# Attention with stacked high and low keys, and the context as one sweep in the following head

## The chip, the core and the metric

The kernel runs on one core of a Trainium2 chip. Its engines work side by side, each through its own instructions in their order, and wait for one another by semaphores: TensorE (PE) multiplies matrices into PSUM, VectorE (DVE) and ScalarE (ACT) work on vectors and read PSUM, GpSimd (POOL) works on vectors in SBUF, and SyncE (SP) issues transfers. The metric is the device time of one execution in microseconds.

## The reference, cut to what matters

Four batches of 512 tokens attend to 1601 context rows each, in 16 heads; a mixture of experts follows, which the change leaves as it is. `x` is normalized, and kv and the queries get rotary factors.

```python
q_hk = (hidden_q @ Wq.T).reshape(Bv, Sv, H, K)
q_big = jnp.einsum('bshk,hkq->bshq', q_hk, w_kc_q)          # 128 -> 384, then rope
q_r = jnp.einsum('bshq,hqr->bhsr', q_big, W_qr)             # 384 -> 64
k_r = jnp.einsum('bld,hdr->bhlr', kv_r, W_kr)               # 128 -> 64
scores = jnp.einsum('bhsr,bhlr->bhsl', q_r, k_r)
attn = jax.nn.softmax(scores, axis=-1)
ctx_c = jnp.einsum('bhsl,bld->bhsd', attn, kv_r)
ctx_lat = jnp.einsum('bhsd,hkd->bhsk', ctx_c, w_kc_kv)
return ctx @ Wo.T
```

## The kernel before, in words

**High and low.** TensorE takes operands in a short float format (fp32r), so every operand is kept as a pair: `hi` on ScalarE copies a tile to the short format, and `low` on VectorE or GpSimd takes the rest, tile minus high. `split_product` makes a product of three matmuls, high by high, high by low and low by high.

**Folds.** In batch 0 two pairs of weights are multiplied on the chip and kept in DRAM: W_qr with W_kr (`fold_score`, stored to `g_scratch`) and w_kc_kv with Wo (`fold_output`). So the scores are the product of a 128-row query qc with kvT, the turned kv itself, for every head.

**A head** goes through four stages t, one for each tile of 128 queries. In each stage TensorE makes four chunks of scores (402 keys each, `scores`), and after each chunk it turns (transposes) a group of the exponentials of the stage before (`turn`). VectorE takes the maximum of each chunk, then nmax; ScalarE takes the four exponentials, with nmax as bias. Between them ScalarE takes the high and VectorE the low of each turned group (`turn_hi`, `turn_lo`), into eT. There are two turn banks, so a turn waits for the low of the group two before it. `scores` of stage t+1 waits for the exponential of the same chunk of stage t, since both use one bank.

**Behind the four chunks** of each stage other work stands in TensorE's order: for the next head chain_a (x by Wq), chain_b in three parts (with the rope on VectorE behind each, `chain_rope`) and chain_c (qc); for the head before, the output products (`project`, added to x1 by `add_output`); and the context, eT by kv. The context is made in two halves of 256 queries, each in three parts of 13 matmuls: half 0 at the ends of stages 2 and 3 of its own head and of stage 0 of the next, half 1 in stage 1 of the next.

**Around.** `batches` and `heads_of` set the loops; `Place.has(d)` says whether head h+d exists. A batch has a prologue (norm, turned x and kv, the chains of head 0), 16 heads and a drain in which the last head's context and outputs end. item_bank is the one bank for the chains. SP's queue loads weights some heads ahead, each load waiting until its place is free.

## Time and profile before

| what | value |
|---|---|
| time, median of 3 runs | 2880.59 us (2879.26 to 2883.45) |
| span of the profiled execution (first to last instruction) | 2876.9 us, so the runs lie 2.4 to 6.6 us above it |
| PE busy | 2734.5 us, 95% of the span, 16308 matmuls |
| DVE busy | 2094.3 us, 73% |
| ACT busy | 1702.7 us, 59% |
| POOL busy | 812.1 us, 28% |
| mean granted clock of TensorE | 0.982 of full speed |

A busy share says how much of the span an engine had an instruction running, not that the instruction was as fast as it can be, nor that the end hung on it. The granted clock is the share of full speed (2.4 GHz) that the chip gave TensorE.

### The profile page before, as it was taken

The page shows a single profiled execution, that of the slowest core. Times are in us where ns is not written, and L with a number is a line of the kernel's source. Part 1 is how long each engine was busy: PE and PEld are TensorE (multiplying, and loading weights), DVE is VectorE, ACT ScalarE, POOL GpSimd, SP SyncE. Part 2 cuts the span into 40 slices and gives each one's busy share as a digit, 9 for nine tenths or more (in the row PEclk, how much of TensorE's full clock was granted, in tenths as well). Part 3 has the DMA queues.
Part 4 walks back from the last instruction along what each step waited for, and adds up shares of the span by engine and source line. Part 5 has one row for each costly group of instructions (what it writes and reads, how often), then busy time and mean ns, then how long its engine had stood idle before and what let it go on. Part 6 is the DMA issues. An engine that isn't in the chain of part 4 may idle for free. (4 is left out here: it accounts for less than half of the span.)

```text
span 2876.9 us, 50846 instructions
## 1 busy us (share of the span) xinstructions
PE 2734.5 (95%) x16308; PEld 2344.0 (81%) x16308; DVE 2094.3 (73%) x4258; ACT 1702.7 (59%) x4063; POOL 812.1 (28%) x632
## 2 busy tenths in 40 slices
PE   5999999988999999979999999799999997999997
PEld 4888888877888888858888888588888886788886
DVE  6777777776777777767777777677777776767765
ACT  4666666655666666646666666466666666434443
POOL 2333333322333333123333332233333330111111
PEclk9999999999999999989999999899999999999999
DMA  3111111020000000110100001100000005001000
GB/s 103 39 39 38 38 38 35 26 72 30 27 26 26 26 26 22 44 42 27 32 26 26 26 26 46 39 28 26 26 26 26 26 13 202 20 28 33 29 26 26
DMA packets 58217, 106.08 MB, mean 37 GB/s; under 512 B 6404, under 2 KB 29192, under 8 KB 56456
## 3 DMA queue, kind: packets, MB, share of 16 engines
q1 hardware_dynamic: 54984, 92.26, 10.0%
q0 software_dynamic: 2560, 8.39, 0.9%
q10 hardware_dynamic: 576, 4.19, 0.4%
q8 instruction: 54, 0.88, 0.1%
q14 instruction: 43, 0.35, 0.0%
HBM read 89.09 MB, written 15.73 MB: 36 GB/s over the span
## 5 line engine op out<-in xcount | busy, mean ns | idle before, releaser
L594 ACT ACTIVATE eT_hi<-turn_bank 128x512 fp32r<-128x512 f32 (+1 forms) x1024 | 528.9, 518 | 393.2 <-PE turn_bank L444 373.3
L726 DVE TENSOR_TENSOR eT_lo<-turn_bank,eT_hi 128x512 fp32r<-128x512 f32 (+1 forms) x1024 | 596.0, 583 | 76.4 <-ACT eT_hi L594 76.4
L658 ACT ACTIVATE e<-score_bank,nmax 128x402 f32<-128x402 f32 (+1 forms) x1024 | 595.1, 598 | 91.3 <-DVE nmax L844 84.3
L837 DVE TENSOR_REDUCE mx<-score_bank 128x1 f32<-128x402 f32 (+1 forms) x1024 | 578.5, 566 | 57.6 <-PE score_bank L391 57.6
L444 PE MATMUL turn_bank<-ident,e 128*128 128x128 f32 (+1 forms) x3328 | 547.8, 278 | 15.6 <-DVE eT_lo L726 12.3
L444 PEld LDWEIGHTS turn_bank<-ident,e 128*128 128x128 f32 (+1 forms) x3328 | 395.3, 140 | 147.0 <-issue 67.6
L389 PE MATMUL score_bank<-kvT_hi,qc_hi 128*128 128x402 f32 (+1 forms) x1024 | 420.3, 410 | 8.3 <-DVE qc_lo L726 5.2
L391 PE MATMUL score_bank<-kvT_hi,qc_lo 128*128 128x402 f32 (+1 forms) x1024 | 354.0, 346 | 0.0
L390 PE MATMUL score_bank<-kvT_lo,qc_hi 128*128 128x402 f32 (+1 forms) x1024 | 353.4, 345 | 0.0
L336 POOL TENSOR_TENSOR wo_lo<-wo_in,wo_hi 128x512 fp32r<-128x512 f32 x64 | 83.9, 1311 | 809.2 <-ACT wo_hi L594 809.2
L336 POOL TENSOR_TENSOR qr_lo<-straight,qr_hi 128x512 fp32r<-128x512 f32 x188 | 240.6, 1294 | 249.3 <-ACT qr_hi L594 249.3
L336 POOL TENSOR_TENSOR wr_lo<-wr_in,wr_hi 128x768 fp32r<-128x768 f32 x64 | 117.8, 1841 | 475.7 <-ACT wr_hi L594 475.7
L351 POOL TENSOR_TENSOR straight<-straight,turned_q 128x512 f32<-128x512 f32 x180 | 229.5, 1289 | 4.6
L473 PEld LDWEIGHTS ctx_bank<-eT_hi,kvl_hi 128*128 128x128 f32 (+1 forms) x1664 | 210.9, 188 | 19.5 <-DVE eT_lo L726 4.6
L473 PE MATMUL ctx_bank<-eT_hi,kvl_hi 128*128 128x256 f32 (+1 forms) x1664 | 218.4, 281 | 5.8 <-DVE ctxT_lo L726 2.9
L473 PE MATMUL ctx_bank<-eT_hi,kvl_lo 128*128 128x256 f32 (+1 forms) x1664 | 221.1, 283 | 0.0
L1123 ACT ACTIVATE hid<-hid 128x512 f32<-128x512 f32 x128 | 80.7, 635 | 231.6 <-DVE hid L1232 231.4
L473 PE MATMUL ctx_bank<-eT_lo,kvl_hi 128*128 128x256 f32 (+1 forms) x1664 | 216.4, 280 | 0.0
L473 PEld LDWEIGHTS ctx_bank<-eT_lo,kvl_hi 128*128 128x128 f32 (+1 forms) x1664 | 209.2, 188 | 5.0
L658 ACT ACTIVATION_READ_ACCUMULATOR e<-score_bank,nmax 128x1 f32 x1024 | 211.8, 207 | 0.0
L473 PEld LDWEIGHTS ctx_bank<-eT_hi,kvl_lo 128*128 128x128 f32 (+1 forms) x1664 | 207.6, 188 | 4.6
L1045 PE MATMUL hid_bank<-ew_hi,zT_hi 128*128 128x512 f32 x512 | 208.0, 406 | 2.7 <-DVE kept_ew L1162 2.7
(165 smaller groups left out, 5026.9 us busy)
## 6 DMA issues: line engine op xcount, KB each, us to landing
wq_in<-in_w_first SPq DMA_DIRECT2D x64, 256.0 KB, 2.6
wr_in<-in_w_first SPq DMA_DIRECT2D x64, 192.0 KB, 2.4
wo_in<-wo_scratch SPq DMA_DIRECT2D x48, 256.0 KB, 2.7
wr_in<-g_scratch SPq DMA_DIRECT2D x48, 192.0 KB, 2.4
early_ew<-in_expert_w SPq DMA_DIRECT2D x8, 1024.0 KB, 16.1
fold_in<-in_w_fold SPq DMA_DIRECT2D x16, 320.0 KB, 3.1
x_next<-in_x SPq DMA_DIRECT2D x4, 1024.0 KB, 6.1
wo_scratch<-wo_in SPq DMA_DIRECT2D x16, 256.0 KB, 2.1
```

What stands on the lines that cost most here:

```text
L336: return nc.gpsimd.tensor_tensor(out, full, f32(high), ALU.subtract)
L351: nc.gpsimd.tensor_tensor(straight[:, m, :], straight[:, m, :], turned_q[:, m, :], ALU.add).then_inc(rope_sum, 1)
L389: nc.tensor.matmul(out, w[0], xx[0], start=first, stop=False)
L390: nc.tensor.matmul(out, w[0], xx[1], start=False, stop=False)
L391: return nc.tensor.matmul(out, w[1], xx[0], start=False, stop=last)
L444: mm = nc.tensor.transpose(turn_bank[g % 2][0:rows, i, :], e32[t % 2][:, lt * P:lt * P + rows], ident[:])
L473: mm = nc.tensor.matmul(out, kvl[kp][0:rows, lt, :], eT[half][ep][0:rows, lt, :], start=(part == 0 and lt == 0), stop=(part == 2 and lt == ...
L594: return nc.scalar.activation(out, in_, ACT.Copy)
L658: nc.scalar.activation(e32[t % 2][:, lo:lo + width], score_bank[:, c, 0:width], ACT.Exp, bias=nmax[:, at.p, t:t + 1], accum_out=sums[:, at ...
L726: return nc.vector.tensor_tensor(out, full, f32(high), ALU.subtract)
L837: nc.vector.tensor_reduce(mx[:, c:c + 1], score_bank[:, c, 0:width], AX.X, ALU.max).then_inc(max_part, 1)
L1045: nc.tensor.matmul(out_ap, w[0], xx[0], start=first, stop=False)
```

## The change

1. The scores: W_qr and W_kr are no longer folded. chain_c multiplies with W_qr written twice side by side, so qc holds its 64 rows twice. The keys of a head are made on the chip, for two heads at once (`keys`, `keys_between`: kvT by a pair of W_kr, 64 rows for each head), and go into one tile kr of 128 rows, 64 of the high and 64 of the low (`keys_hi`, `keys_lo`, the low written to the other half of the partitions). A chunk of scores is then two matmuls: qc high and qc low, each by the stacked keys. Each head makes two of the four chunks of keys of the next pair, in stages 0 and 3, in item_bank.
2. The context is one sweep over all 512 queries, in four groups of key tiles, all in the following head: group 0 at the end of stage 0, groups 1 to 3 between the chunks of stage 1. eT is one pair of 512 columns, with one high and one low of the context a head for two.
3. chain_b(0) and chain_b(2) move in between the chunks (1, 1) and (2, 1), and the rope operations with them.
4. To make room, e32 has one buffer for two, wq_lo lies over wq_in, qr_lo over straight, x_next over straight, trig_k over the turned x (and is loaded for each batch), and x1 begins with a load of x.

```diff
-WQ = D + CQ
+WK = D + 2 * CQ
+KEYS_AT = [(0, 1), (3, 1)]
...
+            def load_query(h, before):
+                if before is not None:
+                    sp.wait_ge(qa_ready, before)
+                sp.dma_start(wq_in[:], one(w_first, h)[:, 0:D]).then_inc(wq_loaded, 16)
...
+            def keys_between(at, i):
+                n = at.n + 1
+                if i == 0:
+                    pe.wait_ge(wk_lo, n + 1)
+                    pe.wait_ge(qc_lo, n)
+                else:
+                    pe.wait_ge(rope_mult, n * 3 + 3)
+                lo, width, _ = CHUNKS[2 * at.p + i]
+                split_product(item_bank[:, 0:width], [w[:] for w in wk[1 - at.p]],
+                              [k[:, lo:lo + width] for k in kvT], True, True).then_inc(kr_ready, 1)
+            def keys_taken(at, i):
+                pe.wait_ge(kr_lo, (at.n + 2 - at.p) * 4 + (4 * at.p + 2 * i + 2))
...
                 q = [w[:, t * P:(t + 1) * P] for w in qc[at.p]]
-                split_product(score_bank[:, c, 0:width], q, [k[:, lo:lo + width] for k in kvT], True, True).then_inc(scores_ready, 1)
+                k = kr[at.two][at.p][:, lo:lo + width]
+                nc.tensor.matmul(score_bank[:, c, 0:width], q[0], k, start=True, stop=False)
+                nc.tensor.matmul(score_bank[:, c, 0:width], q[1], k, start=False, stop=True).then_inc(scores_ready, 1)
...
+            def context(n, g, first=False):
+                if g == 0:
+                    pe.wait_ge(e_lo, n * 16 + 16)
+                    if not first:
+                        pe.wait_ge(ctx_lo, n)
+                for kp, ep in ((0, 0), (0, 1), (1, 0)):
+                    for lt in GROUPS[g]:
+                        rows = min(P, L - lt * P)
+                        mm = nc.tensor.matmul(ctx_bank[:], kvl[kp][0:rows, lt, :], eT[ep][0:rows, lt, :],
+                                              start=(kp + ep == 0 and lt == 0), stop=(kp == 1 and lt == LT - 1))
+                mm.then_inc(pv_part, 1)
...
+                        if at.has(2) and (t, c) in KEYS_AT:
+                            keys_between(at, KEYS_AT.index((t, c)))
+                        if t == 1 and c < 3 and at.has(-1):
+                            context(n - 1, c + 1)
+                        if (t, c) == (1, 1) and at.has(1):
+                            chain_b(n + 1, 0)
+                        if (t, c) == (2, 1) and at.has(1):
+                            chain_b(n + 1, 2)
                     if t == 0:
                         if at.has(-1):
-                            context(n - 1, 0, 2)
+                            context(n - 1, 0, at.h == 1)
...
-                        if at.has(0):
-                            context(n, 0, 0, at.h == 0)
                     if t == 3:
                         if at.has(1):
+                            if at.has(2):
+                                keys_taken(at, 1)
                             chain_c(n + 1)
...
-                        if at.has(0):
-                            context(n, 0, 1)
...
+            def keys_lo(n, two, c, bank):
+                lo, width, _ = CHUNKS[c]
+                for p in (0, 1):
+                    own, other = slice(p * R, (p + 1) * R), slice((1 - p) * R, (2 - p) * R)
+                    dve.wait_ge(kr_hi, n * 4 + (2 * c + p + 1))
+                    low(kr[two][p][other, lo:lo + width], bank[own, 0:width],
+                        kr[two][p][own, lo:lo + width]).then_inc(kr_lo, 1)
...
                 if not first:
-                    dve.wait_ge(pv_done, b * 2 * H - 1)
+                    dve.wait_ge(pv_part, b * 4 * H)
...
+                        if (t, c) == (1, 1) and at.has(1):
+                            chain_rope(n + 1, 0)
+                        if (t, c) == (2, 1) and at.has(1):
+                            chain_rope(n + 1, 2)
```

The pieces are from head 1 of batch 0. On TensorE the end of its stage 0 stood so before: the last scores, the last turn, a third of the first half of the context, the output fold (fold_in, in batch 0 alone), and the beginning of chain_a (xnT by wq).

```order
L391 MATMUL score_bank<-kvT_hi,qc_lo 128x396
L444 MATMUL turn_bank<-ident,e_1 65x128
L473 MATMUL ctx_bank<-eT_hi,kvl_lo 128x256 x13
L459 MATMUL turn_bank<-fold_in 128x512
L389 MATMUL item_bank<-xnT_hi,wq_hi 128x512
L390 MATMUL item_bank<-xnT_lo,wq_hi 128x512
```

And so it stands after.

```order
L453 MATMUL score_bank<-kr_1,qc_lo 128x396
L468 MATMUL turn_bank<-ident,e 65x128
L488 MATMUL ctx_bank<-eT_hi,kvl_hi 128x512 x4
L488 MATMUL ctx_bank<-eT_lo,kvl_hi 128x512 x4
L488 MATMUL ctx_bank<-eT_hi,kvl_lo 128x512 x4
L475 MATMUL turn_bank<-fold_in 128x512
L384 MATMUL item_bank<-xnT_hi,wq_hi 128x512
L385 MATMUL item_bank<-xnT_lo,wq_hi 128x512
```

The third part of half 0 has given way to the beginning of the sweep, three times four matmuls of 512 columns that wait for every low of the head before.

On TensorE the end of stage 2 of the same head stood so before: the last turn, chain_b(2) (qk by wr), two output products (wo by ctxT), a third of the context, the scores of stage 3.

```order
L444 MATMUL turn_bank<-ident,e_1 65x128
L389 MATMUL item_bank<-qk_hi,wr_hi 128x512
L390 MATMUL item_bank<-qk_lo,wr_hi 128x512
L391 MATMUL item_bank<-qk_hi,wr_lo 128x512
L389 MATMUL turn_bank<-wo_hi,ctxT_hi 128x512
L390 MATMUL turn_bank<-wo_lo,ctxT_hi 128x512
L391 MATMUL turn_bank<-wo_hi,ctxT_lo 128x512
L389 MATMUL turn_bank<-wo_hi,ctxT_hi 128x512
L390 MATMUL turn_bank<-wo_lo,ctxT_hi 128x512
L391 MATMUL turn_bank<-wo_hi,ctxT_lo 128x512
L473 MATMUL ctx_bank<-eT_hi,kvl_hi 128x256 x13
L389 MATMUL score_bank<-kvT_hi,qc_hi 128x402
```

After:

```order
L468 MATMUL turn_bank<-ident,e 65x128
L384 MATMUL turn_bank<-wo_hi,ctxT_hi 128x512
L385 MATMUL turn_bank<-wo_lo,ctxT_hi 128x512
L386 MATMUL turn_bank<-wo_hi,ctxT_lo 128x512
L384 MATMUL turn_bank<-wo_hi,ctxT_hi 128x512
L385 MATMUL turn_bank<-wo_lo,ctxT_hi 128x512
L386 MATMUL turn_bank<-wo_hi,ctxT_lo 128x512
L452 MATMUL score_bank<-kr_1,qc_hi 128x402
```

Only the two output products are left between the last turn and the next scores.

On VectorE stage 2 ended so before: the third and fourth chunk with the lows of the turned groups, nmax, the third rope operation (straight, turned_q), the additions to x1.

```order
L837 TENSOR_REDUCE mx<-score_bank 128x1
L726 TENSOR_TENSOR eT_lo<-turn_bank,eT_hi 128x4x128
L837 TENSOR_REDUCE mx<-score_bank 128x1
L726 TENSOR_TENSOR eT_lo<-turn_bank,eT_hi 65x128
L844 TENSOR_REDUCE nmax<-mx 128x1
L733 TENSOR_TENSOR straight<-item_bank,cos_q 128x512
L739 TENSOR_TENSOR turned_q<-item_bank,sin_q 64x512
L740 TENSOR_TENSOR turned_q<-item_bank,sin_q 64x512
L784 SCALAR_TENSOR_TENSOR x<-turn_bank,recip,x_next 128x512 x2
```

After:

```order
L762 TENSOR_TENSOR straight<-item_bank,cos_q 128x512
L768 TENSOR_TENSOR turned_q<-item_bank,sin_q 64x512
L769 TENSOR_TENSOR turned_q<-item_bank,sin_q 64x512
L866 TENSOR_REDUCE mx<-score_bank 128x1
L755 TENSOR_TENSOR eT_lo<-turn_bank,eT_hi 128x4x128
L866 TENSOR_REDUCE mx<-score_bank 128x1
L755 TENSOR_TENSOR eT_lo<-turn_bank,eT_hi 65x128
L879 TENSOR_REDUCE nmax<-mx 128x1
L812 SCALAR_TENSOR_TENSOR x<-turn_bank,recip,x 128x512 x2
```

The rope operation has moved from behind nmax to ahead of the third chunk.

## Rows read from the trace of the kernel before

**Rows 1.** Windows, us: length; PE, PEld, DVE, ACT, POOL busy; clock; DMA share; GB/s.
```profile
900.00:1000.00 100.00, 99.44 (x635) 87.39 (x635) 74.58 (x154) 66.32 (x170) 34.51 (x27) 1.00 0.09 28
```

**Rows 2.** Timeline, VectorE (start, duration): lows of qk, first and last of 14, two batches.
```profile
86.06 0.69 DVE L726 TENSOR_TENSOR qk_lo<-item_bank,qk_hi 128x512 fp32r<-128x512 f32 x1 [2.70 <-ACT qk_hi L594]
...
567.19 0.69 DVE L726 TENSOR_TENSOR qk_lo<-item_bank,qk_hi 128x512 fp32r<-128x512 f32 x1 [2.70 <-ACT qk_hi L594]
...
706.06 0.69 DVE L726 TENSOR_TENSOR qk_lo<-item_bank,qk_hi 128x512 fp32r<-128x512 f32 x1 [2.54 <-ACT qk_hi L594]
...
1156.63 0.69 DVE L726 TENSOR_TENSOR qk_lo<-item_bank,qk_hi 128x512 fp32r<-128x512 f32 x1 [2.56 <-ACT qk_hi L594]
```

**Rows 3.** Timeline, TensorE, one head of the second batch: start, duration, line, operation.
```profile
913.26 0.34 PE L389 MATMUL score_bank<-kvT_hi,qc_hi 128*128 128x402 f32 x1
...
913.81 0.60 PE L444 MATMUL turn_bank<-ident,e 128*128 128x128 f32 x4
914.17 0.43 PE L389 MATMUL score_bank<-kvT_hi,qc_hi 128*128 128x402 f32 x1
...
920.95 0.40 PE L389 MATMUL item_bank<-qk_hi,wr_hi 128*128 128x512 f32 x1
...
921.64 1.68 PE L473 MATMUL ctx_bank<-eT_hi,kvl_lo 128*128 128x256 f32 x13
923.16 0.34 PE L389 MATMUL score_bank<-kvT_hi,qc_hi 128*128 128x402 f32 x1
...
926.88 0.49 PE L389 MATMUL item_bank<-qk_hi,wr_hi 128*128 128x512 f32 x1
...
930.94 0.34 PE L389 MATMUL score_bank<-kvT_hi,qc_hi 128*128 128x402 f32 x1
```

**Rows 4.** Timeline, VectorE, the same head.
```profile
914.70 0.57 DVE L837 TENSOR_REDUCE mx<-score_bank 128x1 f32<-128x402 f32 x1
...
915.78 0.57 DVE L837 TENSOR_REDUCE mx<-score_bank 128x1 f32<-128x402 f32 x1
...
918.62 0.14 DVE L844 TENSOR_REDUCE nmax<-mx 128x1 f32<-128x4 f32 x1
...
919.05 0.69 DVE L733 TENSOR_TENSOR straight<-item_bank,cos_q 128x512 f32<-128x512 f32 x1
919.66 0.68 DVE L736 TENSOR_TENSOR turned_q<-item_bank,sin_q 128x512 f32<-128x512 f32 x1
...
928.48 0.68 DVE L733 TENSOR_TENSOR straight<-item_bank,cos_q 128x512 f32<-128x512 f32 x1
...
930.59 1.41 DVE L784 SCALAR_TENSOR_TENSOR x<-turn_bank,recip,x 128x512 f32<-128x512 f32 x2
931.92 0.57 DVE L837 TENSOR_REDUCE mx<-score_bank 128x1 f32<-128x402 f32 x1
...
937.72 0.69 DVE L726 TENSOR_TENSOR qc_lo<-item_bank,qc_hi 128x512 fp32r<-128x512 f32 x1 [1.39 <-ACT qc_hi L594]
```

**Rows 5.** Timeline, ScalarE, the same head.
```profile
918.80 0.60 ACT L658 ACTIVATE e<-score_bank,nmax 128x402 f32<-128x402 f32 x1 [1.16 <-DVE nmax L844]
...
921.09 0.64 ACT L594 ACTIVATE wo_hi<-wo_in 128x512 fp32r<-128x512 f32 x1
921.61 0.64 ACT L594 ACTIVATE wq_hi<-wq_in 128x512 fp32r<-128x512 f32 x1
...
924.34 0.60 ACT L594 ACTIVATE eT_hi<-turn_bank 128x512 fp32r<-128x512 f32 x1 [0.60 <-PE turn_bank L444]
```

**Rows 6.** Groups by line and form: count, busy us, mean ns, idle ahead.
```profile
L726 DVE TENSOR_TENSOR ctxT_lo<-ctx_bank,ctxT_hi 128x256 fp32r<-128x256 f32 x128 | 54.4, 425 | 87.6 <-ACT ctxT_hi L594 87.6
...
L594 ACT ACTIVATE ctxT_hi<-ctx_bank 128x256 fp32r<-128x256 f32 x128 | 49.3, 385 | 175.2 <-PE ctx_bank L473 175.2
```

**Rows 7.** Windows, end of the first batch, columns as in rows 1.
```profile
637.00:638.00 1.00, 0.00 (x0) 0.00 (x0) 0.96 (x5) 0.59 (x1) 1.00 (x1) 1.00 0.01 3
639.00:642.00 3.00, 2.93 (x10) 1.91 (x9) 1.62 (x3) 0.00 (x0) 1.16 (x1) 0.52 0.52 158
```

More of the change, by code:

```diff
@@ L148, in attention @@
     kvl = pair("kvl", [P, LT, C])
+    kr = [[sb(f"kr{two}_{p}", [P, LK], F32R) for p in (0, 1)] for two in (0, 1)]
     wo = pair("wo", [P, D])
@@ new lines, in load_fold, with store_o, place @@
+            def load_fold(h):
+                if not (isinstance(h, int) and h == 0):
+                    sp.wait_ge(made_o, h)
+                sp.dma_start(fold_in[:], one(w_fold, h)).then_inc(fold_loaded, 16)
+            def store_o(h):
+                sp.wait_ge(copied_o, h + 1)
+                sp.dma_start(one(fold_o, h), wo_in[:]).then_inc(o_stored, 16)
+            def load_weights(b, first, last):
+                n0 = b * H
+                before = lambda h: None if first and isinstance(h, int) and h == 0 else n0 + h
+                def place(h, has):
+                    if has(2):
+                        load_query(h + 2, before(h + 2))
+                    if first:
+                        if has(-1):
+                            store_o(h - 1)
+                            load_fold(h)
+                    else:
+                        load_out(h, n0 + h)
+                    if has(2):
+                        load_rotary(h + 2, before(h + 2))
+                    if has(3):
+                        load_keys(h + 3, before(h + 3))
+                load_query(0, before(0))
+                load_rotary(0, before(0))
+                load_keys(0, before(0))
+                if first:
+                    load_fold(0)
+                load_keys(1, before(1))
+                load_query(1, before(1))
+                load_rotary(1, before(1))
+                load_keys(2, before(2))
+                load_residual(b, first)
+                if not first:
+                    sp.wait_ge(o_stored, H * 16)
+                at = lambda h: lambda d: 0 <= h + d < H
+                place(0, at(0))
+                with sp.Fori(1, H - 3) as h:
+                    place(h, lambda d: True)
+                for h in range(H - 3, H - 1):
+                    place(h, at(h))
@@ L509, in head @@
                             pe.wait_ge(copied_o, n)
-                        if t == 2 and c == 0 and at.fold and at.has(2):
-                            pe.wait_ge(copied_g, n + 3)
                         if t > 0 and at.has(0):
@@ L643, in head @@
                         if t == 0 and g == 1 and at.has(1):
-                            rotary_weights_hi(n + 1, at.fold)
+                            rotary_weights_hi(n + 1)
+                        if at.has(2) and (t, g) in KEYS_AT:
+                            keys_hi(n + (2 - at.p), 1 - at.two, 2 * at.p + KEYS_AT.index((t, g)), item_bank)
                     if t == 2 and at.has(1):
@@ L673, in head @@
                         query_weights_hi(n + 2)
+                    if t == 2 and at.has(2):
+                        key_weights_hi(n + 2, at.p)
             def norm_root(b):
@@ L709, in batch @@
                 chain_hi(n0, 1)
+                for c in range(3):
+                    keys_hi(n0, 0, c, score_bank[:, c])
                 inputs_hi(b, 7)
@@ L927, in batch @@
                 first_rope(n0, 2)
+                for c in range(3):
+                    keys_lo(n0, 0, c, score_bank[:, c])
                 inputs_low(b, 7)
```

393 lines of the change are left out of this document (162 added, 231 removed).

## The prediction

> **What bounds the kernel now.** I read the stretches first. In a hundred microseconds of the second batch TensorE is busy 99.4% at the full clock, VectorE 75%, ScalarE 66%, GpSimd 35% and the DMA engines 9% [rows 1]. Then the length of a head, as the distance between successive lows of qk on VectorE: from the first to the last of fourteen, the first batch takes 481.13/13 = 37.0 us a head, the second 450.57/13 = 34.66 [rows 2]; the last two are taken to be like it. Third, TensorE's timeline through one head of the second batch [rows 3]. The reader is to see that each group of matmuls starts where the one before it lets go. Three score matmuls take 0.55 us (0.18 each), four transposes 0.36, three matmuls of 512 columns 0.69 (0.23 each), thirteen of 256 columns 1.52 (0.117 each). So TensorE is the bound, and one would read off that work taken from it is time won.
>
> The timelines of the other engines say under what condition that holds. There is a ring from stage to stage: the scores of stage t, the maxima on VectorE with the lows of the turned tile between them, nmax, the exponentials on ScalarE, and only then scores(t+1, 0), because it waits for exp_done. VectorE needs 1.08 us a chunk (0.60 for the low, as rope operations of the same size are 0.61 apart, and 0.48 for the maximum) and 4.06 from the first maximum to the end of nmax [rows 4]; the four exponentials take 2.29 [rows 5]. TensorE hides the ring with what it does between the last turned tile of a stage and the next scores: in stage 2, from 926.88 to 930.94, 4.06 us of chain_b, two projections and a third of the context [rows 3]. nmax is out there 5.4 us after the stage's first scores, just ahead of the rope operation at 928.48 [rows 4], and with an exponential of 0.6 behind it that is 1.7 us before TensorE asks for the next scores at 930.94. The ring has that slack and no more.
>
> **The change, part by part: TensorE's sum.** A chunk of scores has two matmuls for three: 16 x 0.18 = 2.9 us less a head. The keys add two chunks of three matmuls, 6 x 0.18 = 1.1. The context goes from 78 x 0.117 = 9.1 to 39 x 0.23 = 9.0. TensorE has 2.0 us a head less to do, 32.6 for 34.66. The score fold of batch 0 goes too; of the 2.4 us that its heads are longer I let half stay for the output fold, an estimate.
>
> **What the other engines get.** Each head has four more highs and four more lows of 64 x 402, a form that no row has. From 256 and 512 columns a high lies between 0.385 and 0.60 us and a low between 0.425 and 0.69 [rows 4 to 6]. By column 402 falls at 0.51 and 0.58, and I take 0.6 for a low since its partitions are shifted, as in the third rope operation, whose two halves take 0.7 each. VectorE's total stays under 30 us, so by sums nothing but TensorE would bind. The order decides.
>
> **A walk through one full head**, each stage counted from the start of its first scores, releases added at about 0.05 us.
>
> Stage 0. scores(0,0) is released by qc_lo. VectorE has two additions behind qc_lo (1.33, of which 1.2 are left), ScalarE's exponentials of the stage before, which follow the high of qc and so began at -0.9, end at 1.4, and the first high of a turned tile (0.6) at 2.0. First low, maximum, low: 3.75. Two key lows: 5.0. Maximum, low, maximum, short low: 6.85. context(0) waits for all sixteen lows of the head, and so for this last one, where before a third of the context that had long been released stood here. TensorE has done everything ahead of it by 4.0 and stands for 2.9 us. Twelve matmuls of 512 columns: 9.7. chain_a, behind it in the queue: 12.4.
>
> Stage 1. Two chunks of scores and turns (1.45), 24 context matmuls (5.7 with the changes of operand) and chain_b(0) (0.7) end at 7.95, when VectorE, which stands at chain_rope(0), can go on. Rope pair 1.29, then maximum, low, maximum, short low, nmax: 11.1. First exponential 0.6 and its release: scores(2,0) at 11.85. TensorE was ready at 10.4; before, the stage took 9.90 [rows 3].
>
> Stage 2. The first exponential began at -0.7. Four of them: 1.6. wo and wq highs, 0.52 each: 2.65. The context's high 0.6: 3.25. Its low, on which VectorE stands: 3.9. Two chunks: 6.05. The third rope operation, which stood behind nmax and now stands ahead of it, 2.11 [rows 4]: 8.15. Maximum, low, maximum, short low, nmax: 10.1. Exponential: 10.85. TensorE has 5.1 us of work in it, before it took 7.78.
>
> Stage 3. Exponentials from -0.7 to 1.6, wk high 0.2, first high of a tile: 2.4. Low, maximum, low: 4.1. Two key lows: 5.3; only then is item_bank free for chain_c. Nine matmuls with their latency: 7.6. qc high 0.6 and qc low 0.69: 9.0.
>
> Together 44.1 us for 34.66: the sum is not TensorE's but the ring's, 9.5 us a head more. Of the other edits: on SP's queue the load of wq now waits for chain_a instead of the low of wq, and its high comes only behind the exponentials of stage 1, some 12 us later; the wr load, the second trig load and the reload of x1 have more than a stage each, and the DMA engines are 9% busy. They cost nothing unless a load exceeds some 8 us. GpSimd, 35% busy, gets one short low a head, behind all that others wait for. The single e32 costs nothing, since the highs ahead of the exponentials wait for the same turns.
>
> **The clock.** Where TensorE stood the whole microsecond from 637, it ran at 0.52 of the full clock (its 1.2 GHz level) from 639 to 642, fully busy [rows 7]. The stall in stage 0 is longer than that microsecond, and in stage 2 TensorE has 1.3 us of work in the 6.9 before its projections. Three microseconds at half rate are 1.5 us of work lost. I count 1.5 for the context in stage 0, on the path, and 0.9 for the projections and first turn of stage 3, partly covered: 2.4 a head, 46.5 in all. The ends are nothing, and 5.8 if all of the context in stage 0 (2.8) and chain_c (2.1) run slow.
>
> **Edges.** Per batch: about one and a half heads at the ends of a batch, where parts are missing, at the same rate (14 us); the key products of the next batch wait for the whole context (9.0) and not for its first 1.5, 7.5 more; the four chunks of keys ahead of the first head put eight lows on VectorE, 5. I take 27, between 15 and 45.
>
> **Sum.** 39 heads x 11.85 = 462, 13 heads of batch 0 x 10.7 (45.3 + 2.4 for 37.0) = 139, 4 x 27 = 108: 709 us on the median of 2880.6, which lies 3.7 over the profiled span. That gives 3590.
>
> **Rivals.** (1) The ring as forecast with the clock falling twice a head: 3590, chance 0.52. (2) The ring, and the clock stays up, because the transposes in between are enough: 9.5 x 39 + 8.3 x 13 + 108 = 586, so 3470; chance 0.2. For it: TensorE has some work in every part of stage 2. (3) The clock stays low through most of stages 2, 3 and 0: 44.1 + 5.8 a head, 3770; chance 0.12. (4) Only the stalls of stages 0 and 2 are real, 1 and 3 run at TensorE's 10.4 and 7.2: 40.9 a head, 3300; chance 0.09. (5) On the other side, TensorE stays the bound: 64 x 2.0 = 128 saved, 13 x 1.2 = 16 us of score fold saved, the edges paid: about 2845; chance 0.06. It needs nmax of stage 2 within 4.5 us of its first scores; before it came at 5.4, and now the context low and the third rope operation stand ahead of it. Against it also speaks that nothing on VectorE can pass an operation that waits. The Trainium skill (Perfetto Trace Analysis, Identifying the Most-Contended Engine) says that matmul busy share is a poor measure of closeness to the roofline and that the share of weight loading is the better one; here these are 99.4% and 87% [rows 1], so by the page TensorE had some room already and the gain of this rival would shrink to 0.87 of it, some 125 us. The back-to-back starts speak for the first number.
>
> **How the numbers follow.** A measurement of this kernel tells 0.2%, about 6 us, from no change. Only rival 5 is faster: 0.06; nothing ends near zero except a chance in between, 0.01; slower 0.93. The range leaves out rival 5 and most of rival 4, and goes from the second rival with the cheapest key lows (0.6 a head, 31 us) and edges (48 us), 3390, to a little past the third, 3780.
>
> **What would show it.** Lows of qk 44 to 49 us apart in the second batch; TensorE busy about 72% there and a granted clock under 1.00; its idle time ahead of the context put down to VectorE's eT_lo, some 2.9 us a head, and ahead of the scores to ScalarE's e, some 4 to 6 us a head over stages 1 to 3; VectorE idle ahead of the context's low, put down to ScalarE. Key lows near 0.58 us. I am wrong if the lows of qk lie 33 us apart and TensorE is still busy 99%; or if the spacing is right and the stalls stand elsewhere, above all at the loads.

## The result, and the profile after

The changed kernel takes 3724.99 us (median of 4 runs, 3722.38 to 3727.68) for 2882.02 of the kernel before beside it: a ratio of 1.2924, 95% interval 1.2906 to 1.2942. That is inside the range given, and 135 us above the predicted 3590.

First the length of a head, as in [rows 2]: the lows of qk on VectorE, first and last of fourteen, in the first and the second batch of the changed kernel.

```profile
104.64 0.69 DVE L755 TENSOR_TENSOR qk_lo<-item_bank,qk_hi 128x512 fp32r<-128x512 f32 x1 [2.68 <-ACT qk_hi L607]
...
749.19 0.69 DVE L755 TENSOR_TENSOR qk_lo<-item_bank,qk_hi 128x512 fp32r<-128x512 f32 x1 [2.71 <-ACT qk_hi L607]
...
933.32 0.69 DVE L755 TENSOR_TENSOR qk_lo<-item_bank,qk_hi 128x512 fp32r<-128x512 f32 x1 [7.93 <-ACT qk_hi L607]
...
1558.73 0.69 DVE L755 TENSOR_TENSOR qk_lo<-item_bank,qk_hi 128x512 fp32r<-128x512 f32 x1 [6.46 <-ACT qk_hi L607]
```

644.55/13 = 49.58 us a head in the first batch (before 37.01), 625.41/13 = 48.11 in the second (34.66). The 48.11 are a mean of three kinds: heads of 47.8 to 48.0, called plain heads below; at every fourth one of 50.2 followed by one of 48.4; and at the end one of 45.0. The windows of the same stretch as [rows 1] (PE, PEld, DVE, ACT, POOL busy, clock, DMA share, GB/s):

```profile
900.00:1000.00 100.00, 74.70 (x351) 59.22 (x349) 58.63 (x115) 52.60 (x135) 28.34 (x24) 0.91 0.07 20
```

No engine is full any more. Where the time stands is read from TensorE's timeline of one plain head (the first column is the start, in brackets the idle time ahead and who ended it; it answers to [rows 3]):

```profile
1270.48 0.34 PE L452 MATMUL score_bank<-kr,qc_hi 128*128 128x402 f32 x1
...
1282.47 0.45 PE L452 MATMUL score_bank<-kr,qc_hi 128*128 128x402 f32 x1 [1.25 <-ACT e L680]
...
1287.62 0.63 PE L468 MATMUL turn_bank<-ident,e 128*128 128x128 f32 x4 [2.04 <-DVE eT_lo L755]
...
1292.03 0.76 PE L384 MATMUL turn_bank<-wo_hi,ctxT_hi 128*128 128x512 f32 x1 [3.10 <-DVE eT_lo L755]
...
1294.72 0.54 PE L452 MATMUL score_bank<-kr,qc_hi 128*128 128x402 f32 x1
...
1300.49 0.50 PE L384 MATMUL item_bank<-qr_hi,wr_hi 128*128 128x512 f32 x1 [0.98 <-DVE kr L755]
...
1304.31 0.44 PE L452 MATMUL score_bank<-kr,qc_hi 128*128 128x402 f32 x1
...
1311.38 2.08 PE L488 MATMUL ctx_bank<-eT_hi,kvl_hi 128*128 128x512 f32 x4 [2.94 <-DVE eT_lo L755]
...
1315.61 0.40 PE L384 MATMUL item_bank<-xnT_hi,wq_hi 128*128 128x512 f32 x1
```

The four rows of score_bank<-kr,qc_hi are the first scores of stages 1, 2, 3 and 0; chain_a from 1315.61 takes 2.7, so the next stage 1 begins at 1318.3. The stages take 11.99, 12.25, 9.59 and 14.0 us, together 47.85. TensorE stands 10.3 us of them in the five stalls shown, each for a low on VectorE or an exponential. VectorE and ScalarE through stage 2 of that head (they answer to [rows 4, 5]):

```profile
1285.70 0.69 DVE L755 TENSOR_TENSOR ctxT_lo<-ctx_bank,ctxT_hi 128x512 fp32r<-128x512 f32 x1 [2.51 <-ACT ctxT_hi L607]
...
1288.47 0.68 DVE L762 TENSOR_TENSOR straight<-item_bank,cos_q 128x512 f32<-128x512 f32 x1
...
1292.47 0.14 DVE L879 TENSOR_REDUCE nmax<-mx 128x1 f32<-128x4 f32 x1
```

```profile
1284.02 0.64 ACT L607 ACTIVATE wo_hi<-wo_in 128x512 fp32r<-128x512 f32 x1
1284.54 0.64 ACT L607 ACTIVATE wq_hi<-wq_in 128x512 fp32r<-128x512 f32 x1
1285.07 0.60 ACT L607 ACTIVATE ctxT_hi<-ctx_bank 128x512 fp32r<-128x512 f32 x1
```

VectorE waits for the context's high, which stands behind the exponentials and two weight highs on ScalarE; then the third rope operation takes its turn ahead of the last two maxima; nmax is out 10.1 us after the stage's first scores. The clock in the windows around the two long stalls, columns as above, to be held against [rows 7]:

```profile
1288.00:1292.00 4.00, 0.93 (x6) 0.42 (x5) 3.91 (x7) 2.00 (x4) 3.87 (x4) 0.80 0.33 124
1292.00:1296.00 4.00, 3.97 (x11) 3.31 (x12) 2.31 (x6) 2.61 (x9) 1.56 (x2) 0.50 0.00 0
1308.00:1312.00 4.00, 1.03 (x4) 0.66 (x4) 3.21 (x8) 1.95 (x6) 1.61 (x1) 0.86 0.00 0
1312.00:1314.00 2.00, 2.00 (x6) 1.61 (x5) 0.00 (x0) 1.84 (x8) 0.00 (x0) 0.50 0.00 0
```

After each of the two stalls TensorE works at 0.50 of full rate, the 1.2 GHz level. The view of waits counts the stalls over the run (us in total, times, longest):

```profile
PE turn_bank L384 <- DVE eT_lo L755: 174.1, 64, 3.1
PE ctx_bank L488 <- DVE eT_lo L755: 169.2, 64, 3.0
DVE ctxT_lo L755 <- ACT ctxT_hi L607: 162.9, 61, 11.3
...
PE turn_bank L468 <- DVE eT_lo L755: 146.4, 86, 2.9
...
PE score_bank L452 <- ACT e L680: 97.5, 68, 4.5
...
DVE kv_t L849 <- PE ctx_bank L488: 22.8, 3, 9.1
```

### The profile page after: what moved, and what is told of

It is laid out like the page before. It is cut to its first block and busy times, and to the rows that moved or that the text cites. A ratio compares the mean times of both kernels' runs of the same rounds, so it can differ in the third digit from the quotient of the medians.

```text
span 3726.1 us, 44995 instructions
## 1 busy us (share of the span) xinstructions
PE 2945.0 (79%) x13076; PEld 2330.1 (63%) x13076; DVE 2259.2 (61%) x4434; ACT 1795.9 (48%) x4319; POOL 827.1 (22%) x696
## 5 line engine op out<-in xcount | busy, mean ns | idle before, releaser
L468 PE MATMUL turn_bank<-ident,e 128*128 128x128 f32 (+1 forms) x3328 | 598.1, 297 | 150.9 <-DVE eT_lo L755 146.4
L452 PE MATMUL score_bank<-kr,qc_hi 128*128 128x402 f32 (+1 forms) x1024 | 437.5, 427 | 118.9 <-ACT e L680 97.5
L488 PE MATMUL ctx_bank<-eT_hi,kvl_hi 128*128 128x512 f32 (+1 forms) x832 | 305.9, 488 | 169.2 <-DVE eT_lo L755 169.2
L453 PE MATMUL score_bank<-kr,qc_lo 128*128 128x402 f32 (+1 forms) x1024 | 384.1, 375 | 0.0
L452 PEld LDWEIGHTS score_bank<-kr,qc_hi 128*128 128x128 f32 x1024 | 216.5, 211 | 193.3 <-ACT e L680 159.2
L384 PE MATMUL turn_bank<-wo_hi,ctxT_hi 128*128 128x512 f32 x256 | 140.6, 549 | 192.4 <-DVE eT_lo L755 174.1
L488 PE MATMUL ctx_bank<-eT_lo,kvl_hi 128*128 128x512 f32 (+1 forms) x832 | 273.3, 448 | 0.0
L812 DVE SCALAR_TENSOR_TENSOR x<-turn_bank,recip,x 128x512 f32<-128x512 f32 x256 | 186.0, 747 | 112.8 <-PE turn_bank L386 110.6
L488 PE MATMUL ctx_bank<-eT_hi,kvl_lo 128*128 128x512 f32 (+1 forms) x832 | 247.2, 412 | 0.0
L453 PEld LDWEIGHTS score_bank<-kr,qc_lo 128*128 128x128 f32 x1024 | 217.9, 213 | 19.1 <-issue 0.2
```

What stands on the lines that cost most here:

```text
L384: nc.tensor.matmul(out, w[0], xx[0], start=first, stop=False)
L452: nc.tensor.matmul(score_bank[:, c, 0:width], q[0], k, start=True, stop=False)
L453: nc.tensor.matmul(score_bank[:, c, 0:width], q[1], k, start=False, stop=True).then_inc(scores_ready, 1)
L468: mm = nc.tensor.transpose(turn_bank[g % 2][0:rows, i, :], e32[:, lt * P:lt * P + rows], ident[:])
L488: mm = nc.tensor.matmul(ctx_bank[:], kvl[kp][0:rows, lt, :], eT[ep][0:rows, lt, :], start=(kp + ep == 0 and lt == 0), stop=(kp == 1 and lt ...
L812: nc.vector.scalar_tensor_tensor(x1[:, j, :], out, recip[:, p, j:j + 1], x1[:, j, :], ALU.mult, ALU.add).then_inc(op_done, 1)
```

## The experiments

Three theories stood against each other. Theory 1: the order. The sweep gathers the context where TensorE was busy anyway and puts operations ahead of nmax, so the ring from scores to exponentials lies bare; the clock falls with its stalls. Theory 2: the work. The highs and lows of the keys fill ScalarE and VectorE. Theory 3: only the half clock costs. All runs stand in one table; us a head is the distance from the third to the last low of qk in the second batch, by 13:

| run | us, median | ratio to before, 95% interval | us a head |
|---|---|---|---|
| sweep (context part alone) | 3473.50 | 1.2062 (1.2041 to 1.2082) | 44.28 |
| halves (keys part alone) | 3015.36 | 1.0451 (1.0434 to 1.0468) | 36.68 |
| nokeys | 3477.72 | 1.2060 (1.2040 to 1.2080) | 43.87 |
| halves_nk | 2877.42 | 0.9992 (0.9983 to 1.0002) | 34.59 |
| fill | 3580.86 | 1.2422 (1.2401 to 1.2443) | 45.42 |
| chain_first | 3515.95 | 1.2193 (1.2173 to 1.2214) | 44.83 |
| ctx_early | 3598.70 | 1.2486 (1.2465 to 1.2507) | 45.43 |
| rope_late | 3578.43 | 1.2408 (1.2383 to 1.2433) | 46.04 |
| unroll | 3701.80 | 1.2846 (1.2824 to 1.2867) | 47.59 |
| combo (the four above) | 3274.42 | 1.1370 (1.1351 to 1.1389) | 40.45 |
| halves_t | 3049.75 | 1.0574 (1.0555 to 1.0593) | 37.38 |
| refit | 2960.15 | 1.0273 (1.0256 to 1.0290) | 35.25 |

**The change in its two parts.**

halves, the keys alone (with item 4 of the change, the places in memory and the loads, left as in the changed kernel):

```diff
-    eT = pair("eT", [P, LT, S])
+    eT = [pair(f"eT{f}", [P, LT, HW]) for f in (0, 1)]
...
-                        if t == 1 and c < 3 and at.has(-1):
-                            context(n - 1, c + 1)
-                        if (t, c) == (1, 1) and at.has(1):
-                            chain_b(n + 1, 0)
-                        if (t, c) == (2, 1) and at.has(1):
-                            chain_b(n + 1, 2)
...
+                        if at.has(0):
+                            context(n, 0, 1)
```

> The stacked keys stay; the context goes back to two sweeps of 256 columns at its four old places, chain_b and the rope operations to their old places, and eT to two halves. Theory 1 (the order of the ring makes the loss): the cover behind nmax is back in every stage, so a head costs between TensorE's 33 us and some 37 us, and the time is 2780 to 3020 us. Theory 2 (the new key work on ScalarE and VectorE makes the loss): most of it stays, 47.9 us a head becomes no less than 42, and the time is over 3350 us. Theory 3 (only the half clock makes it): says the same as theory 1 here, since TensorE would be busy.

Measured 3015.36 us, inside theory 1's range at its upper end; theory 2 is out as the main cause. A head costs 36.68, 2.0 more than before, though TensorE has less to do. Theory 3 says the same here and is left to the runs on the clock.

sweep, the context alone (in the kernel before: `context` by groups with all 512 columns, chain_b and chain_rope as in the changed kernel):

```diff
-                            context(n - 1, 0, 2)
+                            context(n - 1, 0, at.h == 1)
...
+                        if t == 1 and c < 3 and at.has(-1):
+                            context(n - 1, c + 1)
...
-                        if at.has(0):
-                            context(n, 0, 0, at.h == 0)
```

> The other half of the change alone: the kernel before, with its three score matmuls and without any key work, but with the context as one sweep of 512 columns, chain_b and its rope operations where the changed kernel has them. TensorE has the same work as before (9.0 us of context for 9.1). Theory 1 (the sweep takes the cover from stages 2, 3 and 0): as in the run nokeys, the sixteenth low, the context's low and the third rope operation stand in the ring and the clock falls for the projections, 43.5 to 45.5 us a head and 3430 to 3570 us. Theory 2 (it takes the shorter scores or the key work to lay the ring bare; the sweep by itself is covered): under 3150 us.

Measured 3473.50 us and 44.28 a head, as theory 1 says. So the sweep alone costs 593 us, the keys alone 132, both 843: 118 more than their sum.

nokeys, the changed kernel with the keys of a batch's first head kept for all, so that it leaves out the keys of the other heads:

```diff
-KEYS_AT = [(0, 1), (3, 1)]
+KEYS_AT = []
...
-        k = kr[at.two][at.p][:, lo:lo + width]
+        k = kr[0][at.p][:, lo:lo + width]
```

> The changed kernel without the key work in the heads: the stacked keys of the first head of a batch serve all its heads, so neither the six matmuls nor the four highs and four lows of 64 rows are done (that part of the computation is left out). Theory 1: two key lows less ahead of the sixteenth low of stage 0 (1.2 us) and about 1 us less ahead of chain_c in stage 3: 2.2 us a head, the time 3560 to 3620 us. Theory 2: the loss goes with them, the time is under 3200 us.

Measured 3477.72, 82 us below theory 1's range and far above theory 2's: 4.2 us a head came back for the 2.2 expected. In a plain head it is 3.7, of which 0.9 in stage 3 and 2.8 in stage 0. TensorE's timeline and the windows of that kernel, the first of them at the end of stage 0, the second in stage 2:

```profile
1119.05 1.21 PE L488 MATMUL ctx_bank<-eT_hi,kvl_hi 128*128 128x512 f32 x4 [1.43 <-DVE eT_lo L751]
```

```profile
1118.00:1122.00 4.00, 2.95 (x13) 2.40 (x14) 1.06 (x4) 2.41 (x8) 0.80 (x1) 1.00 0.00 0
1142.00:1148.00 6.00, 3.06 (x11) 2.23 (x11) 4.78 (x10) 3.01 (x8) 5.68 (x5) 0.54 0.26 98
```

The stall is 1.43 us for 2.94, and behind it the clock is at 1.00: four matmuls take 1.21 us for 2.08, and the whole first group of the context 2.9 for 4.2. In stage 2 the clock still falls. In run sweep the stall of stage 0 is 1.43 us too, with full rate behind it:

```profile
1105.70 1.19 PE L472 MATMUL ctx_bank<-eT_hi,kvl_hi 128*128 128x512 f32 x4 [1.43 <-DVE eT_lo L713]
```

So in the full heads the half rate in stage 0 comes only with both parts together. That is a good part of the 118 us by which they cost more than their sum: over the run the first group of the context takes 88 us more in the changed kernel than in sweep. By the stages of a plain head the two together cost 3.0 us more than their sum in stage 0 (1.5 of the stall, 1.3 of the half rate) and 1.4 less in stage 1, where the changed kernel has no stall at the third turned tile, which in halves is 1.6 us.

**The clock.** fill:

```diff
+            def keep_busy(n):
+
+                pe.wait_ge(ctx_lo, n)
+                for i in range(12):
+                    nc.tensor.matmul(ctx_bank[:], kvl[0][:, i, :],
+                                     kvl[0][:, 0:4, :].rearrange("p t c -> p (t c)"), start=True, stop=True)
...
+                                keep_busy(n - 1)
                             context(n - 1, 0, at.h == 1)
...
+                                keep_busy(n)
                             project(at, 0)
```

> The changed kernel with twelve more matmuls of 512 columns into ctx_bank ahead of the context in stage 0 and twelve more ahead of the projections in stage 2 (their result is overwritten and used by nobody): 5.5 us a head more work for TensorE, all of it in two stalls of 2.9 and 3.1 us. Theory 1 with the clock as a part of it: the clock no longer falls, the first context group takes 2.8 us for 5.0 and two projections 1.4 for 2.7, a head gets 3 to 3.6 us shorter, and the time is 3510 to 3560 us. If the clock is off the path: 3720 us or, where the extra work overhangs the stalls, up to 3760. Theory 3 (the clock makes all the loss): under 3000 us.

Measured 3580.86, 144 us less with 24 more matmuls a head; 2.7 us a head for the 3 to 3.6 expected, and 21 us past the range. TensorE's timeline, and a window of stage 2, show why it is less (the rows of L496 are the added work, first in stage 2, then in stage 0):

```profile
1133.63 4.42 PE L496 MATMUL ctx_bank<-kvl_hi 128*128 128x512 f32 x12
...
1151.76 3.01 PE L496 MATMUL ctx_bank<-kvl_hi 128*128 128x512 f32 x12
...
1154.95 1.20 PE L488 MATMUL ctx_bank<-eT_hi,kvl_hi 128*128 128x512 f32 x4 [0.17 <-DVE eT_lo L766]
...
1157.86 0.40 PE L384 MATMUL item_bank<-xnT_hi,wq_hi 128*128 128x512 f32 x1
```

```profile
1133.00:1134.00 1.00, 1.00 (x6) 0.67 (x5) 1.00 (x2) 0.60 (x1) 1.00 (x2) 0.61 0.96 334
```

In stage 0 the context runs at full rate, 2.9 us for 4.2 (1311.38 to 1315.61 above). In stage 2 the clock had fallen by the time the added work began at 1133.63, after the stall of 2 us at the third turned tile; the twelve matmuls take 4.42 us there for 3.01 and overhang. So the clock is a part of the loss, some 3 us of 13.5 a head. Since it still fell in stage 2, this run alone doesn't settle theory 3 (under 3000); combo below does: the clock is at 1.00 in the window shown there, and the run still takes 394 us more than before.

**The order, one place at a time.** chain_first, stage 0:

```diff
                     if t == 0:
+                        if at.has(1):
+                            if at.has(2):
+                                keys_taken(at, 0)
+                            chain_a(n + 1)
                         if at.has(-1):
                             context(n - 1, 0, at.h == 1)
...
-                        if at.has(1):
-                            if at.has(2):
-                                keys_taken(at, 0)
-                            chain_a(n + 1)
```

> The changed kernel with chain_a ahead of the first context group at the end of stage 0 on TensorE, nothing else. Theory 1: chain_a runs from the key lows (5.0 us after the stage's first scores) to 7.8, past the sixteenth low at 7.0, and so covers that wait and keeps the clock up; context 2.8; the next scores stand at 10.7 for 14.0, 3.3 us a head, some 200 us in all: 3490 to 3570 us. Theory 2 (VectorE and ScalarE are full of the new work): the stall moves to the next scores or turns, and the time stays within 30 us of 3725.

Measured 3515.95: 209 us for one exchange of two groups on one engine, plain heads 44.4 to 44.5 apart. The stall of 2.94 has become this one, ahead of chain_a:

```profile
1124.02 0.50 PE L384 MATMUL item_bank<-xnT_hi,wq_hi 128*128 128x512 f32 x1 [0.94 <-DVE kr L755]
```

ctx_early, the context's split:

```diff
-                    if t == 2 and at.has(-1):
-                        context_hi(n - 1)
...
+                    if t == 1 and at.has(-1):
+                        context_hi(n - 1)
...
-                    if t == 2 and at.has(-1):
-                        context_lo(n - 1)
...
                     if t == 1 and at.has(-1):
+                        context_lo(n - 1)
                         reciprocal(n - 1, 1 - at.p)
```

> The changed kernel with the context's high on ScalarE ahead of the exponentials of stage 1 and its low on VectorE right behind nmax of stage 1, where both stood at the head of stage 2. Theory 1: VectorE no longer waits there (2.51 us), but the lows of the turned tiles still wait for their highs behind the exponentials and the wo and wq highs, so 1.1 us a head is won and no more, 3650 to 3670 us; 1.4 us a head more, down to 3580, if the shorter stall ahead of the projections also keeps the clock up. Theory 2 (ScalarE and VectorE full of work): no change, 3715 to 3735, since no work is taken away.

Measured 3598.70, between the two cases; stage 2 is 1.1 us shorter, as expected. The heads lie 44.5 to 47.9 us apart, where they had been alike; what is seen of that is in the last section.

rope_late, the third rope operation:

```diff
-                        if (t, c) == (2, 1) and at.has(1):
-                            chain_b(n + 1, 2)
...
                     if t == 2:
+                        if at.has(1):
+                            chain_b(n + 1, 2)
                         if at.has(-1):
                             project(at, 0)
```

and the same with chain_rope on VectorE.

> The changed kernel with chain_b(2) at the end of stage 2 on TensorE and its rope operation behind nmax of stage 2 on VectorE, as they stood before the change. Theory 1: nmax of stage 2 comes 2.1 us sooner and chain_b(2) lies in the wait for it: 2.1 us a head, 3590 to 3610 us, and down to 3510 where the clock then stays up for the projections. Theory 2: no change, 3715 to 3735, since VectorE does the same work.

Measured 3578.43, 147 us less and again between the two cases: 2.1 us a head in the second batch and 3.7 in the first. In the second batch stage 2 takes 9.7 to 9.9 us for 12.25, and stage 0 gives 0.3 to 1.3 of it back, since the first group of the context takes 4.4 to 5.3 us there at the half rate for 4.2. In both runs no work was taken away, so theory 2 is out for stage 2 as well.

unroll:

```diff
-    with eng.Fori(0, (H - 4) // 4) as i:
-        for h in range(2, 6):
-            step(Place(None, n0 + i * 4 + h, h % 2, h // 2 % 2, first))
+    for h in range(2, H - 2):
+        step(Place(h, n0 + h, h % 2, h // 2 % 2, first))
```

> The changed kernel with its twelve middle heads of a batch written out instead of a loop of four heads run three times (the loop over two batches stays). If the 2.3 to 3 us that every fourth head takes more are the jump back of the loop, the middle heads are all alike, 47.85 us apart, and 8 of these delays go: 3695 to 3705 us. If they come from something with a period of four heads (the two key buffers and their two halves), 3720 to 3730 with the longer heads still there.

Measured 3701.80; in the second and third batch all heads from the third on are 47.8 to 47.9 apart, but for the last. There the long head was the jump back of the loop. In the fourth batch the heads still go in fours (48.0, 47.8, 49.4, 45.9), which no run explains.

combo, the four edits together:

> The changed kernel, sweep of 512 columns and all, with the edits of the runs chain_first, ctx_early, rope_late and unroll together. Theory 1: nmax of stage 2 comes 3.2 us sooner, stage 0 loses 3.3, the clock falls less or not at all (some 2 us a head that are not yet counted), so 47.85 us a head becomes 39 to 41 and the time 3220 to 3330 us; what is left over TensorE's 33 is the ring's own length, which the sweep no longer covers in stages 2 and 3. Against it: if the four edits take the same waits away, no less than 3400. If order alone made the loss, and nothing of the ring were left, under 2900.

Measured 3274.42 and 40.45 us a head, as expected. The windows:

```profile
1100.00:1200.00 100.00, 82.53 (x412) 62.80 (x411) 73.32 (x147) 61.96 (x159) 34.76 (x29) 1.00 0.09 28
```

The clock stays at 1.00 there, and TensorE still has 17% of the time free, most of it in six stalls a head of 0.5 to 1.7 us, together 6.0, the longest at the third turned tile of stage 2:

```profile
1105.71 0.63 PE L467 MATMUL turn_bank<-ident,e 128*128 128x128 f32 x4 [1.66 <-DVE eT_lo L754]
```

So order and clock, with the 23 us of the loop, give back 451 us of 843; what is left stands in waits of the ring that TensorE has nothing to cover with in this order.

**Can the stacked keys pay with the old context?** halves_t moves two places where TensorE stood in run halves:

```diff
-KEYS_AT = [(0, 1), (3, 1)]
+KEYS_AT = [(0, 1), (3, 0)]
...
-                        if at.has(1):
-                            dve.wait_ge(qa_hi, n + 2)
-                            low(qk[1][:], item_bank[:], qk[0][:]).then_inc(qa_lo, 1)
...
+                        if (t, c) == (1, 1) and at.has(1):
+                            dve.wait_ge(qa_hi, n + 2)
+                            low(qk[1][:], item_bank[:], qk[0][:]).then_inc(qa_lo, 1)
```

> The kernel of the run halves (stacked keys, context in two sweeps) with two moves: the low of qk on VectorE behind the second turned tile of stage 1 instead of ahead of its first maximum (where it waits 2.64 us), and the second keys of a head one chunk sooner in stage 3, so that chain_c doesn't wait 0.87 us for their lows. Theory 1 (only the order decides): TensorE's stalls of 1.63, 0.33 and 0.87 us go, 36.4 us a head becomes 33.6 to 34.4, and the time 2840 to 2900 us. Theory 2 (the new work on ScalarE and VectorE): 2980 to 3020 us.

Measured 3049.75, slower than halves by 34 us and outside both theories. The two stalls moved on, as TensorE's and VectorE's timelines show:

```profile
1114.65 0.32 PE L469 MATMUL turn_bank<-ident,e 128*65 128x128 f32 x1 [1.44 <-DVE eT_lo L769]
...
1131.01 0.63 PE L469 MATMUL turn_bank<-ident,e 128*128 128x128 f32 x4 [1.02 <-DVE eT_lo L769]
```

```profile
1130.17 0.69 DVE L769 TENSOR_TENSOR eT_lo<-turn_bank,eT_hi 128x512 fp32r<-128x512 f32 x1 [1.18 <-ACT eT_hi L618]
```

Key lows one chunk sooner stand ahead of a low for which the last turned tile waits (1.44). And on ScalarE the high of qk still stood ahead of the highs of the turned tiles, so VectorE only waited for the next thing (1.18). I had read the wait off one engine's queue and not looked who feeds the operation behind it.

refit moves TensorE's work into the stalls of halves instead, takes the high of qk along and has its heads written out:

```diff
+                        if (t, c) == (1, 1) and at.has(-1):
+                            context(n - 1, 1, 0)
+                        if (t, c) == (2, 1) and at.has(1):
+                            chain_b(n + 1, 2)
...
                     if t == 3:
+                        if at.has(0):
+                            context(n, 0, 1)
                         if at.has(1):
                             if at.has(2):
                                 keys_taken(at, 1)
                             chain_c(n + 1)
...
+                        if t == 1 and g == 1 and at.has(1):
+                            act.wait_ge(qa_ready, n + 2)
+                            hi(qk[0][:], item_bank[:]).then_inc(qa_hi, 1)
```

> The kernel of the run halves with the heads written out, and TensorE's work put where that run stood: a third of the context between the second and third turned tiles of stage 1 (a stall of 1.65 us there), chain_b(2) between those of stage 2 (0.33), a third of the context ahead of chain_c in stage 3 (0.87); the high and the low of qk stand behind the second turned tile of stage 1. Theory 1 (in the stacked keys the loss is again one of cover, not of work): 36.4 us a head becomes 33.3 to 34.4, and the time 2830 to 2880 us, at or under the kernel before. Theory 2 (the key work on ScalarE and VectorE fills the ring): over 2960 us.

Measured 2960.15 (2955.47 to 2960.66): 55 us better than halves, some of it by the heads written out, but at theory 2's bound of 2960 and far from theory 1's 2830 to 2880. The old stalls are gone; two of 1.0 us stand in their place, in stage 1 and in stage 2:

```profile
1102.73 0.50 PE L384 MATMUL item_bank<-qk_hi,wr_hi 128*128 128x512 f32 x1 [1.01 <-DVE turned_q L779]
...
1109.86 0.47 PE L384 MATMUL turn_bank<-wo_hi,ctxT_hi 128*128 128x512 f32 x1 [0.99 <-DVE eT_lo L769]
```

halves_nk is halves with the edit of nokeys:

> The kernel of the run halves without the key work in the heads (that part of the computation is left out, as in the run nokeys). If the key work on ScalarE and VectorE is what makes the stacked keys slower than three matmuls: TensorE binds again at 31.7 to 32.5 us a head, 2720 to 2770 us. If it is the cover (shorter scores, the wait for the low of qk in stage 1 stays): 33.8 to 34.8 us a head, 2840 to 2900 us.

Measured 2877.42, the kernel before within what can be told apart, 34.3 us for a plain head: inside the range for the cover. Against halves the key work costs 2.1 us a head, its 1.1 us of matmuls included, so here theory 2 has its share. And even without it, 2.9 us less of score matmuls bring only 0.4 us: in this order the kernel before had no more to win on TensorE before the ring binds. Whether another order has more was not tried; no version tried beats it. This run keeps item 4 of the change, so that item has no large cost, unless the shorter scores hide it.

## Why the prediction was right, and where its size was off

**The mechanism.** "Together 44.1 us for 34.66: the sum is not TensorE's but the ring's" holds stage by stage. Forecast and measured in a plain head: stage 1 11.85 and 11.99; nmax of stage 2 at 10.1 and 10.1; the stall ahead of the context 2.9 and 2.94; stage 0 12.4 + 1.5 and 14.0. A key low takes 0.59 for the 0.6 taken. VectorE stands ahead of the context's low, put down to ScalarE, as forecast. Rival 5, TensorE stays the bound, fell: it needs nmax of stage 2 within 4.5 us. Rivals 2 (the clock stays up) and 3 (it stays low most of three stages) fell by the windows, where TensorE works at the half rate for some 5 us from the projections on and some 3 us in stage 0. By the time alone rival 3's 3770 lies nearer than the forecast's 3590; but chain_c, which it counted as slow, runs at the full rate, its nine matmuls 0.23 us apart. Rival 4 fell by stages 1 and 3, which run at the ring's length and not at TensorE's. The Trainium skill (Perfetto Trace Analysis, Identifying the Most-Contended Engine) would rather judge TensorE's headroom by its rate of arithmetic and the share of weight loading, 87% in [rows 1], than by matmul busy time, 99.4%. halves_nk agrees that the 99.4% promised too much, though what held TensorE there were four waits of 0.2 to 0.6 us a head for lows of turned tiles. The Trainium skill (Perfetto Trace Analysis, Optimization Strategy) says that where the most-contended engine changes over time, interleaving the regimes may help. sweep does the reverse, gathering work of TensorE that had lain between the stages, and costs 593 us, which agrees.

That the clock would fall in stage 0 was in part luck. The reason given was that the stall is longer than the microsecond of [rows 7]; but the stall of 1.43 us in sweep and nokeys is longer too, and full rate follows it, and in ctx_early even one of 2.95 us (last section).

**What was 135 us too small.** Three terms of the sum, in us, by the spans of the profiled executions (3726.1 and 2876.9, so 849 apart where the medians are 843):

| term | forecast | measured | difference over the run |
|---|---|---|---|
| 39 heads of the later batches | +11.85 each | +13.45 each | 62 |
| 13 heads of the first batch | +10.7 each | +12.57 each | 24 |
| edges, 4 batches | 108 | 161 | 53 |

Of the 1.6 us a head, 1.35 are in the plain head, at one place: I put the half-rate projections at 0.9 "partly covered" into stage 3. They stand ahead of scores(3, 0) in TensorE's queue and run 2.7 us (1292.03 to 1294.72) for 1.4, all of it on the path, so stage 2 is 12.25 and not 10.85, and the first scores and turn behind them leave stage 3 at 9.59. The rest is the jump back of the loop, 0.5 a head (48.11 for 47.59 in unroll), less 0.2 by the shorter last head; I had foreseen neither.

The edges: from the last low of qk of a batch to the first of the next, sweep takes 22 to 24 us more than before and halves between 2 less and 2 more. So these belong to the context, near the 14 + 7.5 of the forecast; the wait of the next batch's first products of kv (kv_t) for it is 22.8/3 = 7.6 in the waits above, and before there was none. From the first low of a batch to the third, sweep takes 5 to 8 us more and halves 9 to 11 more: the keys, with their chunks ahead of the first head, cost about twice the 5 I took there, and the first full sweep as much as 8 that I left out. The sums are 45, 40 and 40 us between batches, 19 at the start and 17 at the end.

**Where the stalls stand.** I forecast 4 to 6 us a head ahead of the scores, put down to ScalarE's e. It is 1.25; 2.04 stand at the third turned tile and 3.10 at the projections, both put down to VectorE's eT_lo. By the prediction's own sign ("the spacing is right and the stalls stand elsewhere") this part of it was wrong. The ring's length was right, but TensorE meets it sooner, at the first instruction that needs a low, not at the next scores. The loads, which the prediction suspected most, hold ScalarE for 12.6 us in the whole run (wq, five times). TensorE is busy 74.7% for the 72% forecast, at a clock of 0.91; in the plain head shown it is 78%.

**What stays open.** Why refit stops at 35.2 us: its two stalls of 1.0 are seen, and no run took them away. Whether the longer start of a batch (in refit's second batch 33.8 us from the first low of qk to the second for 21.7 before) could be had cheaper was not tried.

## What to carry to other kernels

An engine that is busy 99% of the time may have only as much to win as the ring around it has slack; read that slack (nmax to the next scores, here 1.7 us in stage 2) before pricing work taken away. Work that is bound to nothing, like a third of the context, is worth more as cover in the stage with the longest wait than as a tidy sweep. When a stall is moved, look on each engine in the ring at what comes right behind it and who feeds that: halves_t took two waits away and got two others, and chain_first won 209 us by exchanging two groups.

## What was unexpected of the hardware

The jump back of a loop is not free for an engine in the ring. VectorE and TensorE of the changed kernel where the loop of four heads begins again:

```profile
1352.52 0.34 PE L453 MATMUL score_bank<-kr,qc_lo 128*128 128x402 f32 x1
```

```profile
1351.91 1.40 DVE L812 SCALAR_TENSOR_TENSOR x<-turn_bank,recip,x 128x512 f32<-128x512 f32 x2
1355.27 0.58 DVE L866 TENSOR_REDUCE mx<-score_bank 128x1 f32<-128x402 f32 x1 [1.95 <-PE score_bank L453]
```

The scores are done at 1352.86, VectorE is free at 1353.3, and the maximum starts at 1355.27; the view names the scores all the same. With the heads written out (unroll) the delay is gone, and the run is 23 us shorter.

And the same stall is not always followed by the half rate. Two heads of ctx_early in succession, TensorE's timeline ahead of the context:

```profile
983.80 1.93 PE L488 MATMUL ctx_bank<-eT_hi,kvl_hi 128*128 128x512 f32 x4 [2.94 <-DVE eT_lo L755]
...
1029.94 1.20 PE L488 MATMUL ctx_bank<-eT_hi,kvl_hi 128*128 128x512 f32 x4 [2.95 <-DVE eT_lo L755]
```

Equal stalls, but four matmuls take 1.93 us after the one and 1.20 after the other, and the windows show the clock at 0.50 and at 1.00:

```profile
984.00:986.00 2.00, 2.00 (x6) 1.51 (x6) 0.00 (x0) 2.00 (x7) 0.00 (x0) 0.50 0.00 0
1030.00:1032.00 2.00, 2.00 (x9) 1.64 (x10) 0.00 (x0) 2.00 (x7) 0.00 (x0) 1.00 0.00 0
```

This spreads the heads of that run, and stage 3 adds to it: it takes 9.9 us ahead of the first of these two stalls and 8.8 ahead of the second, since the half rate behind the projections lasts longer.

```profile
967.00:969.00 2.00, 2.00 (x9) 1.81 (x8) 1.24 (x2) 0.77 (x4) 0.00 (x0) 0.50 0.00 0
1015.00:1017.00 2.00, 2.00 (x16) 1.86 (x15) 1.66 (x4) 1.40 (x3) 0.00 (x0) 1.00 0.00 0
```

In the other heads of that batch with this stall it is the same: behind a stage 3 of 9.9 us or more the half rate follows in stage 0, behind one of 8.6 to 8.9 the full rate, but for the two heads behind a jump back. Whether the one brings the other, no run here shows.
